# Writing out the batch loops of two attentions in a two-layer decoder, with constant waits and addresses

## The chip, the cores and the metric

The kernel runs on one core of a Trainium2 chip. The metric is the device time of one execution in microseconds (us), taken as the median over runs of the same program. The engines named below are PE (TensorE), DVE (VectorE), ACT (ScalarE), POOL (GpSimd) and SP (SyncE, which only issues DMAs here).

## The reference, cut to what matters

Two decoder layers work on x, 16 batches of 256 rows by 128. Each layer adds a self-attention, a cross-attention with a context of 64 rows per batch, and a mixture of experts. The change lies in the two self-attentions. Their core is:

```python
# layer 0: 16 heads of 64, causal
q, k, v = x @ Wq, x @ Wk, x @ Wv
scores = einsum('bihd,bjhd->bhij', q, k) * scale + slope * (i - j)
attn = softmax(where(causal, scores, -1e30))
x = x + (einsum('bhij,bjhd->bihd', attn, v) @ Wo + bo)
# layer 1: 16 heads of 8, not causal, distance bias
scores = einsum('bhid,bhjd->bhij', q, k) / sqrt(8) - slope * |i - j|
x = x + (softmax(scores) @ v) @ out_w.T + out_b
```

Each attention works on a layer norm of x, so each batch of 256 rows is independent of the others inside an attention.

## The kernel before, in words

Every engine has its own program, written by hand; the engines meet only at semaphores. A wait names a semaphore and a count, and the counts grow with the batch number b.

**First attention** (`layer0_attention`). The 16 batches go one after the other. A batch has 8 slots, p = 0 to 7, one for each pair of heads. In a slot PE does the scores of the pair (L323, into psS), two turns of earlier probabilities (L369), the projection of the next pair (L311 to L313), a piece of the values (L344 to L346) and the product with the values of an earlier pair (L359). DVE adds the bias and finds the row minimum (L538), inverts the sums (L548), scales one head's probabilities (L552) and empties psM and psO (L587, L562). ACT does the exponentials (L475) and copies psT and psA out (L466, L458). POOL scales the other head's probabilities (L672). The layer norms ride along: in slot 5 DVE normalizes the rows of the batch before (L134), in slot 6 it splits the next batch's columns (`split_next`, L625), and at the end of slot 7 PE turns the normalized rows into psM (`ln.turn`, L147), which has to wait until DVE has emptied psM in that slot (L587).

**Second attention** (`layer1_attention`). A batch has 4 slots, one for each group of four heads. PE turns the row minima (L1701), does the two halves of the scores (L1623, L1628), spreads the next group's queries and keys (L1614, L1617), and multiplies with the values (L1688, 16 matmuls, once a slot). DVE finds the row minima (L1925, twice a slot), adds the turned minima (`shift`, L1934) and divides. In slot 0 DVE also normalizes rows of two batches before (L134), and adds the gathered rows of the next batch (`add_choice`, L1907). POOL's program of this attention is already written out for all batches.

**The loops.** `rounds_ahead` (L184) and `rounds_of_four` (L1584) give each engine its batches: the first one or two and the last one written out, and the ones between as a loop (`eng.Fori`) whose body is one batch. In the loop b is a register. Each wait whose count depends on b needs the count in a register, worked out by a register instruction ahead of it, and an address that depends on b (`bass.ds(b * S, S)`) likewise. The loop of the first attention has 14 passes (b = 1 to 14) on PE, ACT, DVE and POOL; that of the second has 13 (b = 2 to 14) on PE, ACT and DVE.

Of the kernel before, what the change touches and what calls it, by code (L numbers as in the profile page):

```python
# [17 lines left out]
B = 16  # L18
# [165 lines left out]
def rounds_ahead(eng, first, slots):  # L184


    first()
    slots(0, True, True, lambda p, lag: p >= lag)
    with eng.Fori(1, B - 1) as b:
        slots(b, True, True, lambda p, lag: True)  # L190
    slots(B - 1, True, False, lambda p, lag: True)
    slots(B, False, False, lambda p, lag: p < lag)


def layer0_attention(nc, g, d, rest):
# [7 lines left out]
    with ExitStack() as ctx:  # L203
# [84 lines left out]
        def _(pe):  # L288
# [126 lines left out]
            def slots(b, new, prep, has_unit):  # L415
                for p in range(PAIRS):
# [26 lines left out]
                    if p == 7 and has_unit(p, 8):  # L443
                        tail_of_batch_before(b, p, new)

            rounds_ahead(pe, first, slots)

        @block.scalar
        def _(act):
# [71 lines left out]
            def round_weights(k, at):  # L521
                nc.scalar.activation(w_hi[:, k, at], w_in[k][:, at], ACT.Copy, scale=1.0 if k else -(DH0 ** -0.5)).then_inc(w_rounded, 1)

            rounds_ahead(act, first, slots)

        @block.vector
        def _(dve):
# [99 lines left out]
            def first():  # L627
# [7 lines left out]
                for n, at in enumerate((W_HEAD, W_REST)):  # L635
                    for k in range(3):
                        dve.wait_ge(w_rounded, 3 * n + k + 1)
                        nc.vector.scalar_tensor_tensor(out=w_lo[:, k, at], in0=w_in[k][:, at], scalar=1.0 if k else -(DH0 ** -0.5),
                                                       in1=w_hi[:, k, at].bitcast(F32), op0=ALU.mult, op1=ALU.subtract).then_inc(w_split, 1)

            rounds_ahead(dve, first, slots)

        @block.gpsimd
# [426 lines left out]
class SharedExpert:  # L1070
# [46 lines left out]
    def slots(self, step):  # L1117
        def body(r, new, has_unit):
            for p in range(2):
                step(r * 2 + p, p, new, has_unit(p, 1))  # L1120
        return body
# [398 lines left out]
def layer1_attention(nc, g, d, ring):  # L1520
# [15 lines left out]
    with ExitStack() as ctx:  # L1536
# [47 lines left out]
        def rounds_of_four(eng, first, slots):  # L1584

            first()
            slots(0, True, True, lambda p, lag: p >= lag)
            slots(1, True, True, lambda p, lag: p + 4 >= lag)
            with eng.Fori(2, B - 1) as b:
                slots(b, True, True, lambda p, lag: True)  # L1590
            slots(B - 1, True, False, lambda p, lag: True)
            slots(B, False, False, lambda p, lag: p < lag)
# [8 lines left out]
        def _(pe):  # L1601
# [148 lines left out]
            def slots(b, new, prep, has_unit):  # L1750
                for p in range(4):
# [52 lines left out]
                    if p == 3 and not new:  # L1804
                        pe.wait_ge(y_used, b)
                        ln.turn(pe, b - 1, psM)

            rounds_of_four(pe, first, slots)

        @block.scalar  # L1810
        def _(act):
# [51 lines left out]
            def slots(b, new, prep, has_unit):  # L1863
                for p in range(4):
# [24 lines left out]
                    if p == 3 and not new:  # L1889
                        ln.keep(act, b - 1, psM[:, 0:S], act_seen)  # L1890

            rounds_of_four(act, first, slots)

        @block.vector
        def _(dve):
# [88 lines left out]
            def slots(b, new, prep, has_unit):  # L1984
                for p in range(4):
# [28 lines left out]
                    if p == 3 and not new:  # L2014
                        ln.apply(dve, b - 1)

            rounds_of_four(dve, first, slots)

        @block.gpsimd
# [833 lines left out]
```

## Time and profile before

| what | value |
|---|---|
| median of 3 runs | 1570.15 us (1568.83 to 1571.79) |
| the profiled execution's own time | 1570.1 us |
| its span, first to last instruction | 1568.3 us |
| PE matmul busy | 1442.3 us, 92% of the span |
| DVE / ACT / POOL busy | 68% / 64% / 32% |
| mean granted clock of TensorE | 0.964 |

Busy time leaves out register, branch and semaphore instructions. A time stamp counts from the span's first instruction. An "idle before" in square brackets is how long the engine had done no work, and which engine's result ended that; "issue" means that no semaphore which the profile shows ended it.

### The profile page before, as it was taken

How to read it: one execution, taken by the hardware profiler on the slowest of the kernel's cores; microseconds unless marked ns; L12 is line 12 of the kernel's file. 1: busy time of each engine (PE TensorE's matmuls, PEld its weight loads, DVE VectorE, ACT ScalarE, POOL GpSimd, SP SyncE). 2: the span in 40 equal slices, each digit the busy share in tenths (PEclk: the TensorE clock that was granted, in tenths of full speed). 3: DMA queues.
4: the chain of work that ended last, by engine and by line, in shares of the span. 5: the costliest groups of instructions: out<-in, count | busy, mean ns of one | idle time of the engine just before them, and what ended most of it. 6: DMA issues, size and time to landing. Idle time of an engine off the chain costs nothing. (4 is left out here: it accounts for less than half of the span.)

```text
span 1568.3 us, 38755 instructions
## 1 busy us (share of the span) xinstructions
PE 1442.3 (92%) x11636; PEld 1105.3 (70%) x11683; DVE 1068.4 (68%) x3463; ACT 1011.0 (64%) x2667; POOL 503.4 (32%) x860
## 2 busy tenths in 40 slices
PE   7999999999999967789999978999899987999998
PEld 5777777777777745479999855555555556777697
DVE  6777677777777656566666547778777854774665
ACT  6888787888788726336666646666666654664454
POOL 4333233333233226223333131332233204552133
PEclk9999999999999989789999969999999997998999
DMA  7000000000000040101111110000000000000000
GB/s 218 2 0 0 0 0 0 0 0 0 0 0 0 1 168 28 48 14 48 49 48 47 37 56 8 14 13 11 10 13 13 7 1 1 2 1 1 1 27 27
DMA packets 33920, 35.90 MB, mean 23 GB/s; under 512 B 5440, under 2 KB 29504, under 8 KB 32944
## 3 DMA queue, kind: packets, MB, share of 16 engines
q1 hardware_dynamic: 29520, 26.02, 5.2%
q0 software_dynamic: 4320, 8.86, 2.2%
q8 instruction: 45, 0.74, 0.2%
q14 instruction: 35, 0.29, 0.1%
HBM read 26.01 MB, written 8.85 MB: 22 GB/s over the span
## 5 line engine op out<-in xcount | busy, mean ns | idle before, releaser
L672 POOL TENSOR_SCALAR a_prob<-a_prob,a_inv 128x128 f32<-128x128 f32 (+1 forms) x256 | 126.9, 507 | 336.2 <-DVE a_inv L548 336.2
L475 ACT ACTIVATE a_prob<-a_psS,a_low 128x128 f32<-128x128 f32 (+1 forms) x512 | 209.3, 428 | 0.9 <-DVE a_low L538 0.9
L538 DVE CUSTOM_DVE_ANT_0 a_psS<-a_psS,a_bias 128x128 f32<-128x128 f32 (+1 forms) x512 | 167.5, 388 | 42.8 <-PE a_psS L323 38.7
L1842 ACT ACTIVATE a_probT<-a_psZ 128x512 f32<-128x512 f32 x256 | 138.9, 594 | 74.8 <-PE a_psZ L1628 74.7
L1925 DVE TENSOR_REDUCE a_low<-a_psS 128x4 f32<-128x1024 f32 x128 | 156.2, 1221 | 26.8 <-PE a_psS L1628 25.6
L466 ACT COPY a_probT<-a_psT 128x384 f32<-128x384 f32 x256 | 122.9, 480 | 77.8 <-PE a_psT L369 69.3
L369 PE MATMUL a_psT<-ident,a_prob 128*128 128x128 f32 x768 | 132.8, 282 | 4.2 <-ACT a_probT L466 1.8
L323 PE MATMUL a_psS<-a_qk 64*128 64x128 f32 (+1 forms) x1024 | 119.3, 351 | 3.7 <-ACT a_qk L458 1.5
L1364 POOL DMA_INDIRECT ring_rows<-rows_dram,source x71 | 67.4, 950 | 169.2 <-PE e_psX L1451 121.4
L369 PEld LDWEIGHTS a_psT<-ident,a_prob 128*128 128x128 f32 x768 | 84.6, 140 | 46.0 <-issue 34.3
L359 PE MATMUL a_psO<-a_probT,a_v 128*64 128x256 f32 (+1 forms) x1024 | 111.5, 339 | 0.0
L475 ACT ACTIVATION_READ_ACCUMULATOR a_prob<-a_psS,a_low 128x1 f32 x512 | 109.0, 213 | 0.0
L458 ACT COPY a_qk<-a_psA 128x512 f32<-128x512 f32 x128 | 75.2, 587 | 31.9 <-PE a_psA L313 31.9
L359 PEld LDWEIGHTS a_psO<-a_probT,a_v 128*64 128x64 f32 x1024 | 62.1, 136 | 40.1 <-issue 21.6
L323 PEld LDWEIGHTS a_psS<-a_qk 64*128 64x128 f32 x1024 | 67.5, 187 | 25.9 <-issue 16.6
L1509 DVE TENSOR_TENSOR e_hid<-e_act,e_psU 128x512 f32<-128x512 f32 x71 | 48.9, 689 | 49.4 <-ACT e_act L1493 49.4
L1471 PEld LDWEIGHTS e_psY<-down,e_hidT 128*128 128x128 f32 x568 | 74.1, 191 | 7.9 <-issue 2.0
L1623 PE MATMUL a_psS<-a_qk 32*128 32x256 f32 x512 | 66.1, 334 | 11.8 <-DVE a_low L1925 9.2
L1471 PE MATMUL e_psY<-down,e_hidT 128*128 x568 | 74.9, 275 | 1.5 <-ACT e_hidT L1490 1.5
L2030 POOL DMA_INDIRECT a_back<-sorted_out,slot x64 | 61.7, 965 | 40.2 <-DMA sorted_out<-ctx 22.9
L552 DVE TENSOR_SCALAR a_prob<-a_prob,a_inv 128x128 f32<-128x128 f32 (+1 forms) x256 | 70.8, 319 | 4.5
L1493 ACT ACTIVATE e_act<-e_gate 128x512 f32<-128x512 f32 x71 | 44.7, 630 | 42.2 <-DVE e_gate L1506 42.2
(375 smaller groups left out, 4124.7 us busy)
## 6 DMA issues: line engine op xcount, KB each, us to landing
sorted_out<-ctx SPq DMA_DIRECT2D x71, 64.0 KB, 1.6
in_lo<-in_gate_up SPq DMA_DIRECT2D x4, 1024.0 KB, 8.3
x<-in_x SPq DMA_DIRECT2D x8, 256.0 KB, 6.8
down<-in_down SPq DMA_DIRECT2D x1, 2048.0 KB, 16.3
rows_dram<-rows SPq DMA_DIRECT2D x8, 256.0 KB, 2.2
out<-x SPq DMA_DIRECT2D x8, 256.0 KB, 2.3
ring_rows<-rows_dram,source POOLq DMA_INDIRECT x71, 2.6
cw<-in_count_wide SPq DMA_DIRECT2D x1, 1024.0 KB, 4.9
```

Source lines behind the costliest of these rows:

```text
L323: mm = pe.matmul(psS[:, 2 * (p % 2) + k, lo:hi], qk_sb[rows, p % 2, 0, i * P:(i + 1) * P], qk_sb[rows, p % 2, 1, 0:hi - lo], start=True, s ...
L359: mm = pe.matmul(psO[k * DH0:(k + 1) * DH0, lo:hi], v_sb[:, j, h * DH0:(h + 1) * DH0], pt, start=(j == 0), stop=(j == 1), skip_group_check ...
L369: mm = pe.transpose(psT[:, c * P:(c + 1) * P], prob[:, 2 * (q % 4) + k, c * P:(c + 1) * P], g.ident[:])
L458: nc.scalar.copy(qk_sb[:, p % 2, :, :], psA[:]).then_inc(a_kept, 1)
L466: nc.scalar.copy(probT[:, 2 * (q % 2) + k, :], psT[:, 0:CAUSAL]).then_inc(t_kept, 1)
L475: nc.scalar.activation(prob[:, 2 * (p % 4) + k, lo:hi], psS[:, u, lo:hi], ACT.Exp, bias=low[:, u, i:i + 1], scale=-1.0, accum_out=total[:, ...
L538: nc.vector.tensor_tensor_reduce(psS[:, u, lo:hi], psS[:, u, lo:hi], bias0[:, 2 * p + k, lo:hi], 1.0, LEAST, ALU.add, ALU.min, low[:, u, i ...
L552: nc.vector.tensor_scalar(w, w, inv[:, 2 * (q % 2), i:i + 1], None, ALU.mult).then_inc(norm_done[0], 1)
L672: nc.gpsimd.tensor_scalar(w, w, inv[:, 2 * (q % 2) + 1, i:i + 1], 1.0, ALU.mult, ALU.mult).then_inc(norm_done[1], 1)
L1471: mm = pe.matmul(psY[:, 0:D], hidT[:, c * P:(c + 1) * P], g.down[:, bass.ds(e * FC + c, 1), :], start=(c == 0), stop=(c == FC - 1))
L1842: nc.scalar.activation(probT[:, (p + half + 1) % 2, 2 * half + c, :, :].rearrange("p j s -> p (j s)"), psZ[:, c, :], ACT.Exp, scale=-1.0). ...
L1925: v.tensor_reduce(low[:, p % 2, :, :].rearrange("p i (h r) -> p h i r", h=4)[:, 2 * half:2 * half + 2, :, SHIFT], psS[:].rearrange("p c (i ...
```

## The change

Both loops become Python loops, so that the same batches are written out one after the other on each engine, and b is a plain number everywhere:

```diff
@@ rounds_ahead @@
     first()
     slots(0, True, True, lambda p, lag: p >= lag)
-    with eng.Fori(1, B - 1) as b:
+    for b in range(1, B - 1):
         slots(b, True, True, lambda p, lag: True)
     slots(B - 1, True, False, lambda p, lag: True)
     slots(B, False, False, lambda p, lag: p < lag)
@@ rounds_of_four @@
             slots(0, True, True, lambda p, lag: p >= lag)
             slots(1, True, True, lambda p, lag: p + 4 >= lag)
-            with eng.Fori(2, B - 1) as b:
+            for b in range(2, B - 1):
                 slots(b, True, True, lambda p, lag: True)
```

No matmul, activation, copy or DMA is added, removed or moved against the others of its engine. What goes are the loop's branch and counter, and the register instructions ahead of waits and addresses. The order of instructions on PE at the end of a pass of the first attention's loop, before (the last six rows of the body, with the waits in brackets; `a0_` marks semaphores of this attention; a "REGISTER_ALU" or "ISA" row at a loop or wait line is register work):

```order
L359 MATMUL a_psO<-a_probT,a_v 64x128 x2
L145 ISA [waits a0_v_kept]
L147 MATMUL a_psM<-ident,a_ln_rows 128x128 [waits a0_ln_rows_done]
L147 MATMUL a_psM<-ident,a_ln_rows 128x128
L189 REGISTER_ALU
L189 COMPARE_AND_BRANCH
```

and where the branch goes to, the top of the body:

```order
L189 ISA
L319 ISA [waits a0_a_kept]
L323 MATMUL a_psS<-a_qk 128x128 [waits a0_exp_done]
L323 MATMUL a_psS<-a_qk 128x128
L323 MATMUL a_psS<-a_qk 128x256 x2
L365 ISA
L366 REGISTER_ALU [waits a0_norm_done0]
L369 MATMUL a_psT<-ident,a_prob 128x128 [waits a0_t_kept]
```

The same place between two batches now:

```order
L359 MATMUL a_psO<-a_probT,a_v 64x128 x2
L147 MATMUL a_psM<-ident,a_ln_rows 128x128 [waits a0_ln_rows_done,a0_v_kept]
L147 MATMUL a_psM<-ident,a_ln_rows 128x128
L323 MATMUL a_psS<-a_qk 128x128 [waits a0_exp_done,a0_a_kept]
L323 MATMUL a_psS<-a_qk 128x128
L323 MATMUL a_psS<-a_qk 128x256 x2
L369 MATMUL a_psT<-ident,a_prob 128x128 [waits a0_t_kept,a0_norm_done0]
```

Between the turn of the rows (L147) and the next batch's scores (L323) nothing is left, and the waits stand at the matmuls.

On PE in the second attention, the end of the product with the values, and the top of the loop's body, before:

```order
L1628 MATMUL a_psZ<-slopes,distance 128x2x128
L1688 MATMUL a_psO<-a_probT,a_v_aug 32x256 x8
L1589 UNCONDITIONAL_BRANCH
L1589 ISA
L1697 REGISTER_ALU
L1699 REGISTER_ALU
L1701 MATMUL a_psT<-ident,a_low 128x128 x2
L1635 REGISTER_ALU
L1639 ISA
L1623 MATMUL a_psS<-a_qk 128x256
```

and now, between two batches:

```order
L1628 MATMUL a_psZ<-slopes,distance 128x2x128
L1688 MATMUL a_psO<-a_probT,a_v_aug 32x256 x8
L1701 MATMUL a_psT<-ident,a_low 128x128 x2
L1623 MATMUL a_psS<-a_qk 128x256
L1623 MATMUL a_psZ<-a_qm,a_qk 128x256
```

The six register and branch rows around the turn of the minima (L1701) are gone; the matmuls stand as before.

## Rows read from the trace of the kernel before

**Rows 1.** The two loops: stretch, length, busy PE PEld DVE ACT POOL, clock, DMA share, GB/s.

```profile
55.00:520.00 465.00, 457.75 (x3942) 358.22 (x3937) 339.70 (x1648) 366.41 (x1277) 153.27 (x317) 1.00 0.00 0
992.00:1261.00 269.00, 243.42 (x2532) 159.20 (x2567) 213.39 (x516) 178.42 (x360) 73.12 (x104) 1.00 0.04 11
```

**Rows 2.** Timeline of PE, first attention, batch 13 to 14, both in the loop.

```profile
472.63 0.93 PE L323 MATMUL a_psS<-a_qk 64*128 64x128 f32 x8
...
476.51 0.43 PE L147 MATMUL a_psM<-ident,a_ln_rows 128*128 128x128 f32 x2 [0.24 <-DVE a_v L587]
477.10 0.93 PE L323 MATMUL a_psS<-a_qk 64*128 64x128 f32 x8
...
480.63 0.38 PE L323 MATMUL a_psS<-a_qk 64*128 64x128 f32 x2
```

**Rows 3.** Timeline of PE, first attention, batch 14 (loop) to 15 (written out).

```profile
506.14 0.93 PE L323 MATMUL a_psS<-a_qk 64*128 64x128 f32 x8
...
510.39 0.93 PE L323 MATMUL a_psS<-a_qk 64*128 64x128 f32 x8
...
513.92 0.93 PE L323 MATMUL a_psS<-a_qk 64*128 64x128 f32 x8
```

**Rows 4.** Line 189: PE's branch (ns: least, median, most; first and last start).

```profile
L189 PEldq COMPARE_BRANCH  x14: 76/208/238, 74.2 to 510.2; - x14
```

**Rows 5.** Timeline of DVE, first attention, batch 13, slots 5 and 6.

```profile
470.43 0.60 DVE L134 TENSOR_SCALAR a_ln_rows<-x,a_ln_moments,a_ln_power 128x128 f32 x2 [0.93 <-POOL a_ln_power L122]
471.16 0.42 DVE L625 TENSOR_TENSOR a_next_lo<-xnT,a_next_hi 128x256 fp32r<-128x256 f32 x1
```

**Rows 6.** Timeline of PE, second attention, in the loop: batch 6 slot 3 onward.

```profile
1081.88 1.07 PE L1688 MATMUL a_psO<-a_probT,a_v_aug 128*32 128x256 f32 x16
1083.33 0.43 PE L1701 MATMUL a_psT<-ident,a_low 128*128 128x128 f32 x2 [0.38 <-DVE a_low L1925]
...
1087.01 1.07 PE L1688 MATMUL a_psO<-a_probT,a_v_aug 128*32 128x256 f32 x16
...
1092.23 1.07 PE L1688 MATMUL a_psO<-a_probT,a_v_aug 128*32 128x256 f32 x16
...
1097.41 0.42 PE L1688 MATMUL a_psO<-a_probT,a_v_aug 128*32 128x256 f32 x4
...
1104.29 0.42 PE L1688 MATMUL a_psO<-a_probT,a_v_aug 128*32 128x256 f32 x4
```

**Rows 7.** The same where it is written out: batch 0 slot 3 onward.

```profile
947.89 1.07 PE L1688 MATMUL a_psO<-a_probT,a_v_aug 128*32 128x256 f32 x16
949.17 0.44 PE L1701 MATMUL a_psT<-ident,a_low 128*128 128x128 f32 x2 [0.21 <-DVE a_low L1925]
...
952.77 1.07 PE L1688 MATMUL a_psO<-a_probT,a_v_aug 128*32 128x256 f32 x16
...
957.78 1.07 PE L1688 MATMUL a_psO<-a_probT,a_v_aug 128*32 128x256 f32 x16
...
962.88 0.42 PE L1688 MATMUL a_psO<-a_probT,a_v_aug 128*32 128x256 f32 x4
...
969.69 0.42 PE L1688 MATMUL a_psO<-a_probT,a_v_aug 128*32 128x256 f32 x4
```

**Rows 8.** The same from batch 14 slot 3 (loop) to batch 15 slot 0.

```profile
1261.38 1.07 PE L1688 MATMUL a_psO<-a_probT,a_v_aug 128*32 128x256 f32 x16
...
1266.27 1.07 PE L1688 MATMUL a_psO<-a_probT,a_v_aug 128*32 128x256 f32 x16
```

**Rows 9.** Timeline of DVE, second attention: add_choice in the loop, then written out.

```profile
1088.15 0.60 DVE L1907 SCALAR_TENSOR_TENSOR x<-a_back,weight,x  x2
1089.04 0.62 DVE L1907 SCALAR_TENSOR_TENSOR x<-a_back,weight,x  x2 [0.29 <-DVE x L1907]
...
953.91 1.36 DVE L1907 SCALAR_TENSOR_TENSOR x<-a_back,weight,x 128x128 f32<-128x128 f32 x4
```

**Rows 10.** DMA queue that loads PE's instructions, 515 to 545 us (packets, MB, share).

```profile
q8 instruction: 2, 0.03, 0.4%
```

## Prediction

> **What bounds the kernel now.** I read the busy times of the two loops first, then PE's timeline at the seams between batches, and then compared passes of the loops with the batches that are already written out. In the first attention's loop PE is busy 457.75 of 465.00 us, 98%; ACT has 79% and DVE 73% [rows 1]. So this stage goes at PE's pace, and a saving counts only where PE itself stands still. In the second attention's loop PE is busy 243.42 of 269.00 us, 90%, and DVE 79% [rows 1]: here PE and DVE hand each slot back and forth, and a delay on either may count.
>
> The page gives no price for register work, since it isn't counted as busy. But the kernel carries its own experiment: the first and last batches of each attention are written out already, with the same matmuls. The reader should compare start-to-start steps of one and the same matmul group, in the loop and outside it.
>
> **First attention: the seam.** From the scores of slot 7 to those of the next batch's slot 0 takes 477.10 - 472.63 = 4.47 us between two passes of the loop [rows 2], and 510.39 - 506.14 = 4.25 us where the loop is left and batch 15, which is written out, follows [rows 3]. The difference, 0.22 us, is the branch that is taken and the register work behind it: the branch takes PE's sequencer 0.208 us in the median pass, and 0.076 us in the fastest, which I read as the last, the one that falls through [rows 4]. While it runs, no matmul can be queued, and the two short transposes of the turn (L147), the only work queued ahead of it, don't cover it. The loop has 14 passes, so the branch is taken 13 times: 13 x 0.22 = 2.9 us. What the fall-through itself still costs I take as nothing: the turn begins after the same DVE wait on both sides.
>
> The register instructions inside a pass I also cost at nothing on PE, because PE's queue of matmuls hides them: the next step in batch 15, with none of them, takes 513.92 - 510.39 = 3.53 us [rows 3], and in the loop it takes 480.63 - 477.10 = 3.53 us too [rows 2]. So behind the seam nothing new is late: PE's own queue sets the step. If that cover were gone, each would show as a bubble ahead of its matmul.
>
> **First attention: DVE ahead of the seam.** In the pass, PE waits 0.24 us at the turn of the rows for DVE's copy out of psM (L587) [rows 2]. DVE is late there because slot 5 and 6 give it the layer norm and the split of the next columns. The split (L625) begins at 471.16, although the rows ahead of it ended at 470.43 + 0.60 = 471.03 [rows 5]. It reads an address that hangs on b, so a register instruction stands between its wait and itself. From there DVE works without a break to the copy that PE waits for, so I let the whole 0.13 us through: 14 x 0.13 = 1.8 us. The bounds are 0 (the wait is refilled by something else) and the whole wait of 0.24 us, 14 x 0.24 = 3.4 us. I take 1.8, as it is a gap with a known cause. The first attention gives 2.9 + 1.8 = 4.7 us.
>
> **Second attention: four steps.** The product with the values (L1688) starts once a slot. In the loop it starts at 1081.88, 1087.01, 1092.23, 1097.41 and 1104.29 [rows 6], steps of 5.13, 5.22, 5.18 and 6.88 us, together 22.41. Written out it starts at 947.89, 952.77, 957.78, 962.88 and 969.69 [rows 7], steps of 4.88, 5.01, 5.10 and 6.81 us, together 21.80. The difference is 0.61 us a batch.
>
> Batch 1 isn't quite a batch of the loop: it has no rows of an older batch to normalize on DVE in slot 0, so each step has to be justified.
> - The step over the seam, 5.13 against 4.88. PE comes to the turn of the minima 1083.33 - 1081.88 = 1.45 us after the values in the loop, and 949.17 - 947.89 = 1.28 us after them where written out; the idle time ahead of it shrinks from 0.38 to 0.21 us [rows 6, 7]. In the loop two register instructions follow the wait for the minima, and the matmul can be queued only after them. Batch 15, which has the older rows, takes 1266.27 - 1261.38 = 4.89 us [rows 8]. So I count this step, 0.25 us, in full; what is late next there is the same DVE minimum, with 0.21 us.
> - Slot 0 to 1, 5.22 against 5.01. DVE's four additions of gathered rows take 0.60 + 0.29 + 0.62 = 1.51 us in the loop, with an idle 0.29 us in the middle for address registers, and 1.36 us written out [rows 9]. That is 0.15 us on DVE, and PE waits for the shift that follows. The other 0.06 us is register work on PE, as in the next two steps. If the older rows on DVE take the place of what is saved, only 0.06 stays; if the step falls as far as the seam's, to 4.89, it is 0.33. I take 0.21.
> - Slots 1 to 2 and 2 to 3: 0.08 and 0.07 us. No work differs here, so I take them as they are.
>
> 13 passes x 0.61 = 7.9 us. The bounds are 13 x (0.25 + 0.06 + 0.15) = 6.0 us and 13 x (0.25 + 0.33 + 0.15) = 9.5 us.
>
> **What is added.** Code. In the first loop the DMA engines move nothing, 0 GB/s [rows 1], so the loop's code is loaded once and stays; where batch 15 is written out, the queue that serves PE loads two blocks in 30 us [rows 10]. Over the passes written out now, 13 x (33.5 + 21.8) = 719 us (a pass of the first loop takes 510.39 - 477.10 = 33.29 us [rows 2, 3] and the 0.22 us of a taken branch), that is some 48 more blocks. I cost them at nothing: in those 30 us PE kept its 3.53 us step [rows 3], and the DMA engines are idle in the first attention and 4% busy in the second [rows 1]. The rival below has the price if that cover fails.
>
> **The sum.** 4.7 + 7.9 = 12.6 us off the profiled execution's own 1570.1 us (its span of 1568.3 and 1.8 us around it), which is the median of the runs, 1570.15 us, within 0.1 us: 1557.5 us.
>
> **A rule of the Trainium skill beside it.** The page "Advanced Engine Details and Errata", section Control Flow Timing, puts a compare-and-branch at some 108 ns. PE's takes 208 ns here when it is taken [rows 4], so row and page differ and the row decides. By the page's figure alone, 25 taken branches (13 and 12) would be worth 2.7 us as an estimate, and the kernel would take 1567.4 us.
>
> **The rivals.**
> - Only the branches count. If the register work inside the passes is hidden everywhere, and the shorter steps of batch 1 come from DVE having less to do, the seams alone remain: 13 x 0.22 and 13 x 0.25, 6.1 us, 1564.0 us. For it: PE's 3.53 us steps in the first attention. Against it: slots 1 to 2 and 2 to 3 of the second, which differ with equal work. Chance 0.15.
> - More than the sum: DVE's lead removes the whole wait at the turn (3.4 instead of 1.8) and slot 0 to 1 falls to 4.89: 2.9 + 3.4 + 9.5 = 15.8 us, 1554.3 us. Chance 0.12.
> - No change that can be told: in the second attention the hand-over of PE and DVE refills all that is saved, as one waits for the other anyway, and the first attention's seams alone stay: 1567.2 us. Against it stands batch 15's 4.89 us with DVE's full load ahead of it [rows 8]. Chance 0.07.
> - Slower: the load of code shows. A block takes 0.4% of 16 engines over 30 us, halved, 0.96 us [rows 10]. If PE waited for each of the 48 blocks, 46 us would come on top, 1603.5 us; it decides from 12.6 / 48 = 0.26 us a block on. For it: the first loop loads nothing today. Against it: two loads in the stretch around batch 15, without a longer step. Chance 0.05. The Trainium skill speaks on the same side: "Runtime: NRT & Kernel Launch", section Instruction fetch mechanics, says that in straight code the next page is fetched while the current one runs, mostly hidden. The steps of batch 15 agree with that.
>
> **How the numbers follow.** The forecast, 1557.5 us, has 0.61; its own range goes from the low bounds of both attentions, 2.9 + 6.0, to the high one of the first alone, 2.9 + 3.4 + 7.9: 1555.9 to 1561.2. The range for 8 in 10 takes in the rival of the larger gain and that of the seams: 1553.5 to 1564.2. What a measurement of this kernel can tell from no change is about 0.2%, 3.1 us: faster means below 1567.0. The forecast and the first two rivals lie there, 0.88; within 0.2% 0.07; slower 0.05.
>
> **What would show it.** In the changed kernel: the seam of the first attention at 4.25 - 0.13 = 4.12 us from scores to scores, with all other slots as they were, and L147's wait for DVE at about 0.11; the split (L625) right behind the rows; in the second attention the steps 4.89, 5.01, 5.10 and 6.81 in every batch from 2 to 14; instruction blocks loaded all through both attentions. I am wrong if the steps inside a batch stay at the loop's values, if the seams shrink but a wait for ACT or POOL appears in slot 0, or if PE shows idle time that no semaphore ends right behind a load.

## The result, and the profile after

The changed kernel takes 1554.32 us (median of 4 runs, 1551.75 to 1557.4) against 1570.97 us for the kernel before in runs taken beside it (4 runs, 1568.83 to 1572.92). The ratio is 0.9894, with a 95% interval of 0.9877 to 0.9911: 16.65 us off, 14.0 to 19.3 by that interval, where 12.6 were forecast: too small by more than the noise. The profiled execution took 1553.13 us, its span is 1551.4 us, 16.9 less than before.

To see where they come from, I cut both spans at the same matmuls. Times are differences of start times in the two traces:

| stretch | before | after | change | forecast |
|---|---|---|---|---|
| start to the first scores (L323) of batch 1 | 41.02 | 40.49 | -0.53 | 0 |
| first loop: scores of batch 1 to those of batch 15 | 469.37 | 463.11 | -6.26 | -4.7 |
| between the loops, up to the values (L1688) of batch 1, slot 3 | 459.30 | 460.42 | +1.12 | 0 |
| second loop: values of batch 1, slot 3 to those of batch 14, slot 3 | 291.69 | 283.41 | -8.28 | -7.9 |
| from there to the last loop's first L2515 | 216.90 | 213.88 | -3.02 | 0 |
| from there to the last matmul | 86.3 | 86.3 | 0 | 0 |

So 14.5 us lie in the two loops. The other rows, 2.4 us together, belong to code that the change doesn't touch; the loops' share alone lies within the interval of the timed runs.

Busy time of the two loops answers [rows 1] (same columns). The number of batches is the same, the stretches are shorter:

```profile
55.00:512.00 457.00, 454.30 (x3926) 356.78 (x3926) 339.51 (x1640) 362.91 (x1272) 152.93 (x316) 1.00 0.01 2
986.00:1247.00 261.00, 240.68 (x2565) 159.07 (x2558) 209.95 (x516) 177.95 (x360) 73.13 (x104) 1.00 0.05 13
```

PE is now busy 99.4% of the first loop (98% before): of 7.3 us that PE stood still there 2.7 are left, and GB/s went from 0 to 2, which is code.

The seam between batches 13 and 14 in the first attention, the timeline of PE and DVE (start, length), answers [rows 2]:

```profile
466.38 0.93 PE L323 MATMUL a_psS<-a_qk 64*128 64x128 f32 x8
...
469.55 0.42 DVE L587 COPY a_v<-a_psM 128x256 f32<-128x256 f32 x1
470.02 0.44 PE L147 MATMUL a_psM<-ident,a_ln_rows 128*128 128x128 f32 x2
470.39 0.93 PE L323 MATMUL a_psS<-a_qk 64*128 64x128 f32 x8
```

From scores to scores 470.39 - 466.38 = 4.01 us, where 4.47 stood and 4.12 was forecast. To read why, the row of before that pairs with DVE's copy is needed too:

```profile
475.95 0.42 DVE L587 COPY a_v<-a_psM 128x256 f32<-128x256 f32 x1
```

With [rows 2] the seam splits into three pieces. From slot 7's scores to the end of the copy: 3.74 before, 3.59 after. From there to the turn (L147): 476.51 - 476.37 = 0.14 before, 0.05 after. From the turn to the next scores: 0.59 before, 0.37 after. All other slots keep their steps (3.53, and 7.30 in slot 3); only the step from slot 6 to slot 7 shrinks, from 4.09 to 4.06.

DVE's rows ahead of the split, batch 13, answer [rows 5]:

```profile
464.02 0.61 DVE L134 TENSOR_SCALAR a_ln_rows<-x,a_ln_moments,a_ln_power 128x128 f32<-128x128 f32 x2 [0.93 <-POOL a_ln_power L122]
464.75 0.43 DVE L625 TENSOR_TENSOR a_next_lo<-xnT,a_next_hi 128x256 fp32r<-128x256 f32 x1
```

The split starts 464.75 - 464.63 = 0.12 us behind the rows, as late as before (0.13). By the prediction this gap was to close. But the split reads the high part of the columns too, and waits for ACT to round it (L509, the semaphore `next_rounded`). ACT's row ahead of the same split, before and, behind the dots, now:

```profile
470.51 0.41 ACT L509 CAST a_next_hi<-xnT 128x256 fp32r x1
...
464.20 0.41 ACT L509 CAST a_next_hi<-xnT 128x256 fp32r<-128x256 f32 x1
```

From the end of this rounding to the split it is 471.16 - 470.92 = 0.24 us before and 464.75 - 464.61 = 0.14 us now. So 0.10 us did go at the split, behind ACT's row and not behind DVE's own.

PE in the second attention, batch 6 slot 3 onward, answers [rows 6], and DVE's additions answer [rows 9]:

```profile
1073.02 1.07 PE L1688 MATMUL a_psO<-a_probT,a_v_aug 128*32 128x256 f32 x16
...
1077.90 1.07 PE L1688 MATMUL a_psO<-a_probT,a_v_aug 128*32 128x256 f32 x16
...
1082.91 1.07 PE L1688 MATMUL a_psO<-a_probT,a_v_aug 128*32 128x256 f32 x16
...
1088.01 1.07 PE L1688 MATMUL a_psO<-a_probT,a_v_aug 128*32 128x256 f32 x16
```

```profile
1079.04 1.37 DVE L1907 SCALAR_TENSOR_TENSOR x<-a_back,weight,x 128x128 f32<-128x128 f32 x4
```

The steps are 4.88, 5.01 and 5.10 (the fourth is 6.81) in each batch from 2 to 14, which are the steps of the batches that were written out before [rows 7]; the additions have lost their gap. A batch takes 21.80 us where it took 22.44.

The queues that load instructions, over the first loop (75 to 510 us), where before there is no packet at all:

```profile
q8 instruction: 31, 0.51, 0.5%
q14 instruction: 32, 0.26, 0.2%
```

### The profile page after: what moved, and what is told of

Its sections match the earlier page's. It is cut to its first block and busy times, and to the rows that moved or that the text cites. A ratio compares the mean times of both kernels' runs of the same rounds, so it can differ in the third digit from the quotient of the medians.

```text
span 1551.4 us, 36120 instructions
## 1 busy us (share of the span) xinstructions
PE 1435.9 (93%) x11683; PEld 1104.6 (71%) x11683; DVE 1071.0 (69%) x3463; ACT 1008.7 (65%) x2667; POOL 502.9 (32%) x860
## 5 line engine op out<-in xcount | busy, mean ns | idle before, releaser
L475 ACT ACTIVATE a_prob<-a_psS,a_low 128x128 f32<-128x128 f32 (+1 forms) x512 | 209.3, 428 | 0.9 <-DVE a_low L538 0.9
L466 ACT COPY a_probT<-a_psT 128x384 f32<-128x384 f32 x256 | 123.1, 481 | 86.8 <-PE a_psT L369 84.4
L323 PE MATMUL a_psS<-a_qk 64*128 64x128 f32 (+1 forms) x1024 | 119.5, 352 | 1.3 <-ACT a_qk L458 1.3
L475 ACT ACTIVATION_READ_ACCUMULATOR a_prob<-a_psS,a_low 128x1 f32 x512 | 109.0, 213 | 0.0
L323 PEld LDWEIGHTS a_psS<-a_qk 64*128 64x128 f32 x1024 | 67.7, 188 | 22.8 <-issue 18.6
L538 DVE DVE_READ_ACCUMULATOR2_ANT a_low<- 128x1 f32 x512 | 72.5, 142 | 0.0
```

Source lines behind the costliest of these rows:

```text
L323: mm = pe.matmul(psS[:, 2 * (p % 2) + k, lo:hi], qk_sb[rows, p % 2, 0, i * P:(i + 1) * P], qk_sb[rows, p % 2, 1, 0:hi - lo], start=True, s ...
L466: nc.scalar.copy(probT[:, 2 * (q % 2) + k, :], psT[:, 0:CAUSAL]).then_inc(t_kept, 1)
L475: nc.scalar.activation(prob[:, 2 * (p % 4) + k, lo:hi], psS[:, u, lo:hi], ACT.Exp, bias=low[:, u, i:i + 1], scale=-1.0, accum_out=total[:, ...
L538: nc.vector.tensor_tensor_reduce(psS[:, u, lo:hi], psS[:, u, lo:hi], bias0[:, 2 * p + k, lo:hi], 1.0, LEAST, ALU.add, ALU.min, low[:, u, i ...
```

## The experiments

Each kernel differs from the kernel before by what its diff shows, unless it says otherwise. The ratio is to the kernel before in runs on the same chip. "Pass" is the time of one batch in the loop, 33.53 us (first attention) and 22.44 us (second) before. A helper serves most of them; `who` names the engines for which the batches are written out, the others keep the loop:

```python
def passes(eng, who, lo, hi):
    if eng in [getattr(eng.bass, name) for name in who]:
        yield from range(lo, hi)
    else:
        with eng.Fori(lo, hi) as b:
            yield b
```

### One attention at a time

`first_only`, in `rounds_ahead`:

```diff
-    with eng.Fori(1, B - 1) as b:
+    for b in range(1, B - 1):
```

> Only the first attention is written out, on all engines. Both theories: its pass goes from 33.52 to 33.03 us, all of it at the seam (4.475 to 4.010 us), some 6.7 us by the end of the stage, and the second attention keeps 22.44 us a batch. They differ on what lies outside the loops, where the changed kernel lost 1.3 us between the stages and won 2.5 us behind the second attention's loop. Theory (the two loops add up, the rest is the drift of TensorE's clock from run to run): 1570.15 - 6.7 = 1563.5 us, and the end of the second attention as in the kernel before or as in the changed one, without a rule. Rival (the rest belongs to the second loop's code): the end of the second attention exactly as before, granted clock 0.92, and the loss between the stages of 1.3 us is there: 1564.8 us.

`second_only`, in `rounds_of_four`:

```diff
-            with eng.Fori(2, B - 1) as b:
+            for b in range(2, B - 1):
```

> Only the second attention is written out, on all engines. Both theories: steps of the values 4.88, 5.01, 5.10 and 6.81 us in batches 2 to 14, 8.4 us by the end of its loop, and the first attention keeps its pass of 33.52 us. Theory (the rest is drift): 1570.15 - 8.4 = 1561.8 us. Rival (the 2.5 us behind the loop belong to its code): granted clock 1.00 instead of 0.92 over the last 20 us of the second attention, and 1559.3 us.

Measured: `first_only` 1562.89 us (5 runs), ratio 0.9943 (0.9930 to 0.9956); `second_only` 1563.96 us (6 runs), ratio 0.9948 (0.9935 to 0.9960). In the traces the first loop of the one takes 462.89 us (469.37 before) and the second loop of the other 283.83 us (291.69): 6.5 and 7.9 us, each loop on its own. Of the second 8.4 us were expected, and 1561.8 us in all. Two of its steps from slot 1 to 2 (batches 2 and 11) take 5.28 and 5.31 us instead of 5.10; `second_dve` (below) has the same two, the changed kernel none.

What lies behind the second loop went against the rival. The next rows are stretches of 3.3 to 4.6 us around the last but one product with the values, with the same columns as [rows 1] (the granted clock is third from the end): first before, after, `first_only`, `second_only`.

```profile
1285.70:1290.20 4.50, 3.73 (x27) 1.71 (x26) 0.49 (x3) 2.89 (x6) 0.00 (x0) 0.68 0.00 2
```

```profile
1271.50:1274.80 3.30, 2.48 (x28) 1.28 (x26) 0.50 (x3) 2.91 (x6) 0.00 (x0) 1.00 0.00 0
```

```profile
1279.60:1282.90 3.30, 2.45 (x31) 1.31 (x31) 0.49 (x3) 2.91 (x6) 0.00 (x0) 1.00 0.02 5
```

```profile
1280.50:1285.10 4.60, 3.97 (x28) 1.95 (x26) 0.50 (x3) 2.90 (x6) 0.00 (x0) 0.63 0.01 2
```

`first_only`, which keeps the second loop, has the full clock of 2.4 GHz there; `second_only`, which writes it out, spends most of the stretch at 1.2 GHz. So the 3.0 us that the changed kernel won behind the loop are not owed to that loop's being written out. This place makes half of them, 1.5 us in the last products with the values. The other half lies just ahead of the last loop: from the first L2528 to the first L2515 it takes 5.34 us before, at a granted clock of 0.81 over 1470 to 1479 us, and 3.79 us now, at 1.00.

### PE alone, DVE alone, first attention

```diff
-    with eng.Fori(1, B - 1) as b:
+    for b in passes(eng, ('tensor',), 1, B - 1):
```

> The first attention's loop is written out on PE alone; ACT, DVE and POOL keep their loops. Theory (PE's share of the seam is the branch, 0.22 us, and the wait for DVE at the turn of the rows, which stands on a register instruction and lets the transpose go 0.139 us after DVE's copy has ended, against 0.052 us where it stands on the matmul: 0.09 us): seam 4.475 - 0.22 - 0.09 = 4.17 us, 4.2 us in all over 13 to 14 seams, 1566.0 us. Rival (only the branch is PE's; the wait is DVE's being late, and stays): seam 4.25 us, 1567.2 us. Second rival (the code that PE now loads is dear): seams above 4.25 us with gaps that no semaphore ends.

`first_dve` has `('vector',)` instead.

> The first attention's loop is written out on DVE alone. Theory (DVE's register instructions, the one ahead of the split among them, cost PE 0.11 us at the turn and 0.05 us in slot 7): seam 4.475 - 0.16 = 4.31 us, 2.2 us in all, 1567.9 us. Rival (DVE's lead is taken up by PE's own branch and register wait, and shows only once those are gone): seam 4.45 to 4.475 us, 1570 us. Second rival (DVE removes the whole idle 0.24 us at the turn): seam 4.24 us, 1566.9 us.

Measured: `first_pe` 1566.60 us (10 runs), ratio 0.9971 (0.9961 to 0.9981), pass 33.21 us; `first_dve` 1569.18 us (10 runs), ratio 0.9983 (0.9973 to 0.9994), pass 33.43 us. The loop gives 4.1 us with PE alone and 1.1 us with DVE alone. The same seam, batch 13 to 14, in `first_pe`:

```profile
468.70 0.93 PE L323 MATMUL a_psS<-a_qk 64*128 64x128 f32 x8
...
471.96 0.42 DVE L587 COPY a_v<-a_psM 128x256 f32<-128x256 f32 x1
472.44 0.44 PE L147 MATMUL a_psM<-ident,a_ln_rows 128*128 128x128 f32 x2
472.80 0.93 PE L323 MATMUL a_psS<-a_qk 64*128 64x128 f32 x8
```

and in `first_dve`:

```profile
471.44 0.93 PE L323 MATMUL a_psS<-a_qk 64*128 64x128 f32 x8
...
474.66 0.42 DVE L587 COPY a_v<-a_psM 128x256 f32<-128x256 f32 x1
475.22 0.43 PE L147 MATMUL a_psM<-ident,a_ln_rows 128*128 128x128 f32 x2 [0.18 <-DVE a_v L587]
475.85 0.93 PE L323 MATMUL a_psS<-a_qk 64*128 64x128 f32 x8 [0.20 <-ACT a_prob L475]
```

With PE written out the turn starts 0.06 us after the copy and the scores 0.36 us after the turn; with DVE alone the turn stays 0.14 us behind the copy, and the scores come 0.59 to 0.64 us behind the turn in the seams of the loop (0.58 to 0.62 in most before), but the copy ends 3.64 us after slot 7's scores (3.74 before). The rows name ACT's exponentials (L475) as what ended the wait of these scores; but in `first_pe` ACT keeps its loop too, and there they follow after 0.36 us with no wait, so it is PE's branch. So the branch, the register wait and DVE's lead are three separate terms. The rival that only the branch is PE's falls: the seam is 4.10 us, not 4.25. It fell 0.07 us further than expected (4.17), and the step from slot 6 to 7 gave 0.06 of that back, 4.15 instead of 4.09. `first_dve` gave half of what its theory said: most seams take 4.37 to 4.42 us, where 4.31 was expected.

What DVE's lead comes from shows at the split. DVE is ahead two slots earlier: the addition (L591), which in the loop has a register instruction of 86 ns between PE's last matmul of L379 and itself, starts 0.25 us behind slot 4's scores in the loop and 0.11 us written out, and the rows of the layer norm (L134) start 0.21 us earlier. But this lead ends at the split, which waits for ACT. The rows of `first_dve`, batch 13:

```profile
469.04 0.60 DVE L134 TENSOR_SCALAR a_ln_rows<-x,a_ln_moments,a_ln_power 128x128 f32<-128x128 f32 x2 [0.92 <-POOL a_ln_power L122]
469.32 0.41 ACT L509 CAST a_next_hi<-xnT 128x256 fp32r x1
469.86 0.42 DVE L625 TENSOR_TENSOR a_next_lo<-xnT,a_next_hi 128x256 fp32r<-128x256 f32 x1 [0.21 <-issue]
```

The rows end at 469.64, ACT's rounding at 469.73, and the split starts 0.13 us behind the latter. This distance is 0.24 us in each batch of the loop where DVE keeps it (before, `first_pe`), and 0.13 to 0.14 us in each batch but one where DVE is written out; the distance to the rows changes from batch to batch and kernel to kernel (0.01 to 0.23 us). So the register instruction at the split (65 ns on DVE's sequencer, and what its wait adds) costs 0.11 us, and that is what reaches PE: the copy ends 7.72 us after slot 6's scores instead of 7.83, with DVE alone and with PE and DVE (next section).

### What ACT and POOL add

```diff
-    with eng.Fori(1, B - 1) as b:
+    for b in passes(eng, ('tensor', 'vector'), 1, B - 1):
```

> The first attention's loop is written out on PE and on DVE; ACT and POOL keep their loops. Alone, PE took its pass from 33.53 to 33.215 us and DVE from 33.53 to 33.43, together 0.41 of the 0.50 us that all four engines give. Theory (the two help each other: with PE ahead, what DVE gains is no longer swallowed by the register wait in front of the turn): a pass of 33.03 us, seam 4.00 us, like all four engines, 1563 us. Rival (the rest is ACT's or POOL's register work): 33.12 us a pass, 1564.3 us.

`first_no_pool` has `('tensor', 'vector', 'scalar')`.

> The first attention's loop is written out on PE, DVE and ACT; POOL alone keeps its loop. With PE and DVE the pass was 33.10 us, with all four engines 33.03 us, and the difference sits in the step from slot 6 to slot 7: 4.147 against 4.064 us. Theory (ACT's register waits and addresses ahead of the probabilities are late there): 33.03 us a pass, that step at 4.064 us, 1562.9 us. Rival (POOL's, which normalizes half of the probabilities): 33.10 us, 4.147 us, 1563.9 us.

Measured: `first_pe_dve` 1562.07 us (5 runs), ratio 0.9958 (0.9942 to 0.9974), pass 33.10 us; `first_no_pool` 1562.87 us (6 runs), ratio 0.9953 (0.9935 to 0.9971), pass 33.03 us. The two differ by 0.07 us a pass, too little for the timed runs, but plain in the traces. Slot 6 of batch 10 in `first_pe_dve`:

```profile
364.32 0.93 PE L323 MATMUL a_psS<-a_qk 64*128 64x128 f32 x8
...
367.22 0.52 PE L369 MATMUL a_psT<-ident,a_prob 128*128 128x128 f32 x3 [0.21 <-ACT a_probT L466]
368.47 0.93 PE L323 MATMUL a_psS<-a_qk 64*128 64x128 f32 x8
```

and in `first_no_pool`:

```profile
363.08 0.93 PE L323 MATMUL a_psS<-a_qk 64*128 64x128 f32 x8
...
365.90 0.52 PE L369 MATMUL a_psT<-ident,a_prob 128*128 128x128 f32 x3
367.15 0.93 PE L323 MATMUL a_psS<-a_qk 64*128 64x128 f32 x8
```

The step is 4.15 us with a wait for ACT's copy (L466) and 4.07 without. So the rival of the first run was right, something beside PE and DVE remains, and the second run says that it is ACT's register work and not POOL's. ACT sets the split too: with its batches written out, L509 ends 0.09 us earlier against slot 4's scores (9.35 us behind them, not 9.43), and the split and DVE's copy follow 0.07 us earlier. The copy is then at 7.64 us from slot 6's scores, as in the changed kernel (7.65).

### Half the branches

`first_pairs` keeps a loop on all engines, with two batches in its body:

```diff
-    with eng.Fori(1, B - 1) as b:
+    for b in passes_in_pairs(eng, 1, B - 1):
...
+def passes_in_pairs(eng, lo, hi):
+    with eng.Fori(0, (hi - lo) // 2) as r:
+        yield 2 * r + lo
+        yield 2 * r + lo + 1
```

> The first attention's loop stays a loop on all engines but runs 7 passes of two batches each: half of the branches are gone, and every wait and address still hangs on the register. Theory (branch and register waits are separate terms): at the seam inside a pass the turn still starts 0.146 us after DVE's copy, but the scores follow it after 0.37 instead of 0.59 us; seam 4.25 us there and 4.475 us over the branch, 7 x 0.22 = 1.5 us, 1569.2 us. Rival (the 0.22 us are register work too, not the branch): both seams 4.47 us, 1571 us. Second rival (the longer body is loaded anew each pass and that is felt): seams over the branch above 4.6 us, 1571 us or more.

In `first_pe_pairs` PE alone has this body, the others keep theirs.

> PE alone runs the first attention's loop in 7 passes of two batches; ACT, DVE and POOL keep their loops of one batch. When all engines did, 32 blocks of code were loaded over the loop, the same five places in each pass, and DVE stood still for some 0.3 us behind one of them, which took back what the missing branches gave. Theory (the loads are DVE's, ACT's and POOL's, whose longer bodies do not stay; PE's does): no loads over the loop, no longer steps in slot 1, the scores 0.37 us behind the turn inside a pass and 0.59 us behind it over the branch, 7 x 0.2 = 1.4 us, 1569.4 us. Rival (PE's longer body is loaded anew as well): loads on PE's instruction queue in each pass, and steps of PE above 3.54 us behind the branch; no gain, 1571 us.

Measured: `first_pairs` 1570.42 us (10 runs), ratio 1.0001 (0.9991 to 1.0011), the loop 469.31 us; `first_pe_pairs` 1572.30 us (10 runs), ratio 1.0000 (0.9987 to 1.0013), the loop 467.78 us. The seams of `first_pe_pairs` over the branch (batch 10 to 11) and, behind the dots, inside a pass (11 to 12):

```profile
370.81 0.93 PE L323 MATMUL a_psS<-a_qk 64*128 64x128 f32 x8
...
374.68 0.43 PE L147 MATMUL a_psM<-ident,a_ln_rows 128*128 128x128 f32 x2 [0.21 <-DVE a_v L587]
375.28 0.93 PE L323 MATMUL a_psS<-a_qk 64*128 64x128 f32 x8 [0.17 <-ACT a_prob L475]
...
404.32 0.93 PE L323 MATMUL a_psS<-a_qk 64*128 64x128 f32 x8
...
408.20 0.43 PE L147 MATMUL a_psM<-ident,a_ln_rows 128*128 128x128 f32 x2 [0.23 <-DVE a_v L587]
408.56 0.93 PE L323 MATMUL a_psS<-a_qk 64*128 64x128 f32 x8
```

The scores follow the turn after 0.60 us over the branch and after 0.36 inside, and the seams are 4.47 and 4.24 us: the 0.22 us are the branch, with the loop's counter. Its loop is 1.6 us shorter, near the 1.4 expected; the timed runs can't tell that from nothing (their interval is 2 us to either side).

`first_pairs` has the scores 0.36 us behind the turn inside the pass as well, and yet its loop gains nothing: there DVE's copy comes 0.10 us later (3.84 us behind slot 7's scores, 3.74 in `first_pe_pairs`), and slots behind the branch are longer. It loads code again in each pass, over 75 to 510 us:

```profile
q14 instruction: 32, 0.26, 0.2%
```

Five blocks are loaded at the same places of each pass, and DVE stands still behind its branch. DVE's first minimum of batch 3 in `first_pairs`, and in the kernel before:

```profile
110.29 0.30 DVE L538 CUSTOM_DVE_ANT_0 a_psS<-a_psS,a_bias 128x128 f32<-128x128 f32 x1 [2.89 <-issue]
```

```profile
109.46 0.30 DVE L538 CUSTOM_DVE_ANT_0 a_psS<-a_psS,a_bias 128x128 f32<-128x128 f32 x1 [1.49 <-PE a_psS L323]
```

Before, DVE idles 1.49 us until PE's scores end that. With the longer body it idles 2.89 us, and no semaphore ends it ("issue"). DVE makes up most of it; PE's step from slot 1 to 2 is 3.64 to 3.85 us instead of 3.53 in five of the six batches behind a taken branch. `first_pe_pairs` loads two blocks on PE's queue over the whole loop and none on the other, so PE's own longer body stays, and its rival falls. The expectation's "0.3 us behind one of them" was a misreading of mine; the stall is the one shown here.

### PE alone, DVE alone, second attention

```diff
-            with eng.Fori(2, B - 1) as b:
+            for b in passes(eng, ('tensor',), 2, B - 1):
```

> The second attention's loop is written out on PE alone. Theory (branch, register waits and register work of PE, everything but DVE's 0.15 us for address registers in the middle of its additions): steps 4.89, 5.16, 5.10 and 6.81 us, 21.96 instead of 22.44 us a batch, 13 x 0.48 = 6.2 us, 1564.8 us. Rival (PE and DVE refill each other's savings, only both together gain): the seam step falls to 4.89 and the others stay at 5.22, 5.18 and 6.88 us, 13 x 0.27 = 3.5 us, 1567.5 us.

`second_dve` has `('vector',)`.

> The second attention's loop is written out on DVE alone. Theory (only the idle 0.29 us amid the additions counts, 0.15 us net): step from slot 0 to 1 falls from 5.23 to 5.08 us, the others stay at 5.15, 5.18 and 6.88 us, 13 x 0.15 = 2.0 us, 1569 us. Rival (PE's own register waits set every step): all four steps as in the loop, 22.44 us, 1571 us. Second rival (DVE's register work sets the steps of the other slots too): 5.10 and 6.81 us there, 4 us or more in all, 1567 us.

Measured: `second_pe` 1563.23 us (5 runs), ratio 0.9964 (0.9950 to 0.9978), the loop 286.71 us (291.69 before); `second_dve` 1568.93 us (10 runs), ratio 0.9992 (0.9981 to 1.0003), the loop 290.10 us. The first steps from batch 6 slot 3, in `second_pe` and in `second_dve`:

```profile
1080.36 1.07 PE L1688 MATMUL a_psO<-a_probT,a_v_aug 128*32 128x256 f32 x16
...
1085.36 1.07 PE L1688 MATMUL a_psO<-a_probT,a_v_aug 128*32 128x256 f32 x16
...
1090.51 1.07 PE L1688 MATMUL a_psO<-a_probT,a_v_aug 128*32 128x256 f32 x16
```

```profile
1083.24 1.07 PE L1688 MATMUL a_psO<-a_probT,a_v_aug 128*32 128x256 f32 x16
...
1088.37 1.07 PE L1688 MATMUL a_psO<-a_probT,a_v_aug 128*32 128x256 f32 x16
...
1093.46 1.07 PE L1688 MATMUL a_psO<-a_probT,a_v_aug 128*32 128x256 f32 x16
```

PE alone brings the step from slot 0 to 1 from 5.23 to 5.15 and those behind it to 5.10 and 6.81; DVE alone brings it from 5.23 to 5.09 and leaves the others. These are about the shares that the prediction gave them (0.06, 0.08 and 0.07 to PE, 0.15 to DVE). The seam step falls only to 5.00 us with PE alone, where 4.89 was expected, so the gain was 5.0 and not 6.2 us; the last 0.11 us need ACT or DVE as well. Which of the two was not tried.

### The same kernel again, and one loop more

`before_again` is the kernel before with no edit.

> The kernel before, unchanged, profiled a second time. Theory (what moved outside the two loops is drift of TensorE's clock): passes of 33.53 and 22.44 us again, and elsewhere differences of 1 to 2.5 us from the first profile, for instance the last step of the values at 3.3 instead of 4.5 us, or 401 to 405 us from the first attention's last scores to the first values. Rival (the parts outside belong to the code): each of them as in the first profile within 0.3 us, the last step at 4.5 us.

Measured: one run, 1569.92 us. The stretches of the table above are 40.51, 469.41, 459.51, 291.78 and 216.87 us. Against my theory the parts outside the loops stand as in the first profile within 0.6 us, the last step of the values included (4.52 us). But two profiles that agree don't make this a property of the program: 19 timed runs of the kernel before, taken together, take 1565.83 us (mean granted clock 0.966) to 1575.10 us (0.957). Over the 14 profiled executions the stretch between the loops takes 458.0 to 463.4 us, and the one behind the second loop 213.7 to 217.3, though no edit touches their code. The second of them follows the clock of the four rows above: the seven profiles under 214.1 us have the last step of the values at 3.26 us, the five above 216.8 have 4.52 to 4.62, and the two between (214.8 and 215.2 us) have 3.26; its mean granted clock is 0.920 to 0.928 in the seven, 0.913 in the two and 0.898 to 0.906 in the five.

`all_three` is the changed kernel with the last loop written out as well:

```diff
-            with eng.Fori(1, NT // 4 - 1) as r:
+            for r in range(1, NT // 4 - 1):
                 body(r, True, False, lambda p, lag: True)
```

> The changed kernel, with the last loop, that of the second layer's experts (line 2483), written out too. In this loop the down product (L2515) starts every 2.72 us, within a pass and across the branch alike, before and after. Theory (only a seam whose step is longer across the branch, or a wait that ends last on a register instruction, pays): steps of 2.72 us as before, no gain, 1554.3 us. Rival (each taken branch costs PE its 0.2 us anywhere): 5 x 0.2 = 1.0 us and the register work on top, 1553 us or less; it would be seen as steps under 2.72 us.

(L2515 turns the hidden rows; the expectation calls it the down product by mistake.) Measured: 1553.02 us (6 runs), ratio 0.9884 (0.9864 to 0.9904), which can't be told from the changed kernel's 0.9894. Two of the turns in it, and PE's branch of this loop before:

```profile
1476.36 0.60 PE L2515 MATMUL e_psH<-ident,e_hid 128*128 128x128 f32 x4
1479.08 0.60 PE L2515 MATMUL e_psH<-ident,e_hid 128*128 128x128 f32 x4
```

```profile
L2483 PEldq COMPARE_BRANCH  x6: 76/207/208, 1493.3 to 1547.7; - x6
```

The step is 2.72 us as in the loop, though the branch there takes 207 ns too: PE is busy for 58.00 of the 58 us from 1490 to 1548 before, so matmuls that are queued ahead cover it. Reading the step across the branch beforehand told that.

## Why the prediction was right, and where it was not

**The branch, 0.22 us a seam.** Right: 0.59 to 0.37 us from the turn to the scores in the changed kernel, the same with PE alone, and the same between the two seams of `first_pe_pairs`, where the register work stays. The page "Advanced Engine Details and Errata" of the Trainium skill, section Control Flow Timing, has 108 ns for a compare-and-branch; PE's taken branch is 208 ns in its row [rows 4], and the row was the one to go by.

**"The turn begins after the same DVE wait on both sides."** This step failed, and it is the larger of the two terms that the sum for the first attention lacks. The wait is the same, but in the loop a register instruction carries it (L145), and the transpose can be queued only when that is through: 0.14 us from the end of DVE's copy to the turn, against 0.05 with the wait on the matmul itself. That is 0.09 us at each of 14 seams, 1.3 us. `first_pe` shows it by itself. The prediction had read this very mechanism in the second attention (L1701) and not looked for it here.

**Register work inside a pass at nothing on PE.** Right: all steps of 3.53 and 7.30 us stayed.

**DVE's 0.13 us at the split (L625).** Right in place, near in size, and read from the wrong row. A register instruction does hold the split up, but behind ACT's rounding (L509) and not behind DVE's own rows: 0.24 us in the loop and 0.13 written out, so 0.11 us at each seam. The gap to the rows, from which 0.13 was read, is still 0.12 us, so that the number came so near is luck. The wait at the turn was to be 0.11 us and is 0.04, as the term above and the next one shorten it too.

**ACT.** At nothing in the prediction, without a reason, and the second term that the sum lacks: ACT's rounding sets the split, and ACT's register work delays it. 0.07 us a pass, 1.0 us, measured with PE and DVE written out; ACT alone wasn't tried.

The first attention's sum is then 13 x 0.22 = 2.86, 14 x 0.09 = 1.26, 14 x 0.11 = 1.54 and 14 x 0.07 = 0.98 us, 6.6, less 0.34 for one stall (below): 6.3 us, as measured, for 4.7. At the loop's ends two departures nearly cancel: its first pass gives 0.13 us more than these terms, its last one 0.18 less.

**Second attention, 0.61 us a batch.** Its steps came as forecast: 4.88, 5.01, 5.10 and 6.81 us in each batch. It gave 8.3 instead of 7.9 us because the loop's seam step alternates between 5.13 and 5.18 us, and the row that I read has the lower one [rows 6].

**Code at nothing.** Right for PE, whose queue loaded 97 blocks instead of 45 over the whole kernel (52 more, 48 were estimated) without a longer step behind a load. The other queue loaded 74 instead of 35, which the estimate left out. On DVE one place shows it, the split of batch 3:

```profile
133.36 0.61 DVE L134 TENSOR_SCALAR a_ln_rows<-x,a_ln_moments,a_ln_power 128x128 f32<-128x128 f32 x2 [0.93 <-POOL a_ln_power L122]
134.44 0.43 DVE L625 TENSOR_TENSOR a_next_lo<-xnT,a_next_hi 128x256 fp32r<-128x256 f32 x1 [0.47 <-issue]
```

The seam behind it is 4.35 us, 0.34 too long. The same seam is 4.73 us in `first_dve`, and 4.34 to 4.35 in `first_only`, `first_pe_dve`, `first_no_pool` and `all_three`: it is long where DVE's batches are written out, and in no kernel where DVE keeps its loop. In each of the six a load on the queue that serves DVE begins 0.66 to 0.95 us behind this split (in the changed kernel at 135.10), and one does so behind DVE's delay in both long steps of `second_only` and `second_dve`. That DVE's passing from block to block holds it up is what this speaks for; the profile doesn't name it. The Trainium skill, "Runtime: NRT & Kernel Launch", section Instruction fetch mechanics, says that straight code is fetched ahead, mostly hidden, and that a taken branch to a page not at hand has to wait for its fetch. The first agrees with this one stall in 14 batches, the second with DVE's 2.89 us in `first_pairs`.

**The rivals.** "Only the branches" fell with `first_pe` and `second_pe`. "More than the sum" gave 1554.3 us, the time measured, but by other terms: the wait at the turn went nearly whole, as it said, while slot 0 to 1 stayed at 5.01 and not 4.89, and the rest came from ACT and from outside the loops. That its total is the time measured is chance. "No change that can be told" fell, as the interval of the ratio lies clear of 1. "Slower by code" needs PE to wait for its blocks, which it never does.

**What is left.** 14.5 us are the loops', against 12.6. The other 2.4 us of the profile lie outside them. The 3.0 us behind the second loop go with TensorE's granted clock (0.906 over that stretch before, 0.920 now). They are not owed to written-out code, since `first_only` has the shorter end with the loop and `second_only` the longer one without it; the timed `first_only`, 8.6 us faster than before with 6.5 us in its loop, fits them. The 1.1 us lost between the loops stay open: the granted clock there is 0.922 before and 0.915 now, but at 0.915 to 0.918 the profiles take anything from 458.0 to 462.5 us. The 0.5 us ahead of the loops are no more than the two profiles of the kernel before differ by there (41.02 and 40.51). As the timed runs of one kernel spread over 9 us with their clock, no part of the 2.4 us is shown to belong to the changed kernel. What sets the clock from run to run is open.

## What to carry to other kernels

Before a loop is written out, compare the step of one and the same matmul across the branch with that inside the body and with a copy that is written out already: 4.47 against 4.25 us paid, 2.72 against 2.72 did not. Then look at each wait that ends last in the pass and ask whether a register instruction carries it: such a wait gave 0.09 us on PE and 0.11 us on DVE, nearly as much together as the branch. To know which wait ends last, compare its distance to each row that could end it over several batches: the one that stays the same is it. Half a step can give nothing: a body of two batches took fewer branches, but its code was loaded anew in each pass.

## What the runs showed of the hardware that I had not expected

- A wait carried by a register instruction delays what follows it: 0.14 against 0.05 us from the end of DVE's copy to PE's turn, 0.24 against 0.13 us from the end of ACT's rounding to DVE's split.
- A loop body can be too long to stay: no block is loaded over the loop with one batch in the body, 32 with two on all engines, none on that queue with two on PE alone. DVE then idles 2.89 instead of 1.49 us behind the branch.
- The blocks differ by queue: 0.51 MB in 31 is 16 KB on the queue that serves PE, 0.26 MB in 32 is 8 KB on the other.
- The same code ran at a granted clock of 1.00 in some profiles and 0.63 to 0.68 in others over some 4 us. With a second such place it is worth 3 us of a kernel of 1,560, more than several of the terms above; timed runs of one kernel differ by up to 9 us, the fastest with the highest mean clock (0.966) and the slowest with the lowest (0.957).
